# Attention and a quantised layer on one core: exponentials written in runs of 32, V in the matching order, reciprocals stored by heads

## What was changed

`exponentials` writes each row so that 32 neighbouring scores land side by side, where before four neighbours were written far apart; the quarter that a key falls into is now its 32-wide stretch within the tile of keys, where before it was its number modulo 4. `copy_vT` writes the transposed V in the matching order of keys, so its target is now strided. `save_inverse` stores the reciprocals with the heads outermost, so each stored piece is one 4-byte value, and `scale_out` reads `inv_b` and walks `ps_o` in the order in which both lie in memory, writing `o_sb` in stretches of 32. The orders of all engines are changed too; of these only the loop bodies of TensorE and of the DMA queue are shown.

```diff
...
     ("TensorE", "body"): """
-        S7 P5 O1 O2 U1 W0 O3 S8 S9 O4 S10 S11 O5 W1 O6 S12 S13 W2 S14 O7 O8 O9 S15 S16 S17 O10 O11 W3 O12
-        O13 O14 S18 S19 P0' O15 O16 S20 S21 O17 S22 O18 O19 O20 S23 P1' O21 W4 O22 O23 O24 P2' O25 O26 O27
-        P3' O28 S0' U0' O29 O30 O31 W5 S1' S2' O32 S3' P4' O33 O34 O35 W6 S4' S5' O0' W7 S6'""",
+        O0 S6 U1 S7 O1 O2 S8 S9 W0 O3 O4 O5 S10 S11 S12 W1 S13 O6 S14 O7 O8 W2 O9 S15 S16 S17 O10 O11 W3 S18
+        O12 O13 O14 S19 P0' S20 O15 O16 O17 P1' S21 O18 O19 O20 W4 S22 O21 S23 O22 O23 O24 P2' O25 O26 O27
+        P3' O28 O29 W5 O30 O31 U0' P4' O32 S0' S1' O33 O34 O35 W6 S2' S3' S4' W7 S5' P5'""",
...
     ("DMA", "body"): """
-        L2 L3 I1 D5 J1 K0' K1' I2 I3 D6 D7 J2 K2' D8 D9 D10 D11 J3 K3' I4 D12 D13 D14 D15 D16 J4 I5 D17 D18
-        J5 D19 L0' D20 L1' I6 D21 J6 D22 D23 D0' I7 I0' J7 D1' J0' D2' D3' D4'""",
+        I1 D4 D5 I2 J1 K0' J2 K1' D6 D7 D8 D9 I3 D10 D11 K2' J3 K3' I4 D12 D13 D14 J4 D15 L0' D16 D17 D18
+        L1' I5 I6 J5 D19 D20 D21 D22 D23 J6 I7 J7 D0' I0' D1' J0' D2' D3' L2' L3'""",
...
@@ -472,8 +472,8 @@
             def save_inverse(G, t):
                 held(inv_loaded[t % 2], 16 * upto(HALF_TILES, G, t // 2))
                 sp.wait_ge(inv_done, upto(TILES, G, t + 1))
-                dst = inverses[t % 2].rearrange("(q h) -> q h", h=REP)
-                sp.dma_start(dst, row_inv[:, columns_of(t)]).then_inc(inv_saved[t % 2], 16)
+                dst = inverses[t % 2].rearrange("(h q) -> q h", h=REP)
+                sp.dma_start(dst, row_inv[:, columns_of(t)], allow_slow_non_contiguous=True).then_inc(inv_saved[t % 2], 16)
 
             def load_inverse(G, t):
                 held(inv_saved[t % 2], 16 * upto(HALF_TILES, G, t // 2 + 1))
@@ -721,7 +721,9 @@
                 n = 3 * half + 2
                 act.wait_ge(proj_done, upto(PAIRS, g + nxt, n + 1))
                 act.wait_ge(qkT_lo_done, upto(PAIRS, g + nxt, n - 1))
-                nc.scalar.copy(rope_a[:, n % 2, HALF:2 * HALF], ps_s[:, banks["P", n][0], BANK:2 * BANK]).then_inc(vT_copied, 1)
+                to = rope_a[:, n % 2, HALF:2 * HALF].rearrange("d (i k c) -> d i k c", i=KT, c=QUADS)
+                src = ps_s[:, banks["P", n][0], BANK:2 * BANK].rearrange("d (i c k) -> d i k c", i=KT, c=QUADS)
+                nc.scalar.copy(to, src).then_inc(vT_copied, 1)
 
             def copy_v(banks, g, half, nxt):
                 G = g + nxt
@@ -746,11 +748,11 @@
                     act.wait_ge(inv_done, upto(TILES, G, t - 3))
                 act.wait_ge(turned_placed[u % PROB_BUFS], SAVED * upto(TURNS, G, u // PROB_BUFS))
                 act.wait_ge(max_done, NU * G + u + 1)
-                to = prob_unit(u).rearrange("p (c h j k) -> p h j k c", c=QUADS, h=heads, k=QUAD)
+                to = prob_unit(u).rearrange("p (c h j k) -> p h j c k", c=QUADS, h=heads, k=QUAD)
                 for i in range(heads):
                     c = (REP * t + h0 + i) % 16
                     at = i * apart(u) + scores_at(t)
-                    src = ps_s[:, s, at:at + (t + 1) * P].rearrange("p (j k c) -> p j k c", c=QUADS, k=QUAD)
+                    src = ps_s[:, s, at:at + (t + 1) * P].rearrange("p (j c k) -> p j c k", c=QUADS, k=QUAD)
                     nc.scalar.activation(to[:, i], src, ACT.Exp, bias=neg_max[:, c:c + 1],
                                          accum_out=row_sum[:, c:c + 1]).then_inc(exp_done, 1)
 
@@ -1024,10 +1026,10 @@
                 dve.wait_ge(inv_loaded[t % 2], 16 * upto(HALF_TILES, G, t // 2 + 1))
                 dve.wait_ge(oT_lo_done, upto(TILES, G, t))
                 dve.wait_ge(pv_done, upto(NB, G, FIRST_BLOCK[t + 1]))
-                src = ps_o[:, t % OUT_BANKS, :].rearrange("p (a h q) -> p h a q", a=QUADS, h=REP)
-                inv = inv_b[:, t % INV_BUFS, :].rearrange("p (a q h) -> p h a q", a=QUADS, h=REP)
-                nc.vector.tensor_tensor(o_sb[:, :].rearrange("p (h a q) -> p h a q", a=QUADS, h=REP), src, inv,
-                                        ALU.mult).then_inc(o_scaled, 1)
+                to = o_sb[:, :].rearrange("p (h a q) -> p a h q", a=QUADS, h=REP)
+                src = ps_o[:, t % OUT_BANKS, :].rearrange("p (a h q) -> p a h q", a=QUADS, h=REP)
+                inv = inv_b[:, t % INV_BUFS, :].rearrange("p (h a q) -> p a h q", a=QUADS, h=REP)
+                nc.vector.tensor_tensor(to, src, inv, ALU.mult).then_inc(o_scaled, 1)
 
             def add_y(banks, g, t, nxt):
                 if first_step(g) or not isinstance(g, int):
```

More of the change, by code:

```diff
@@ L79 @@
     ("TensorE", "first"): """
-        N0' N1' N2' N3' N4' N5' P0' N6' P1' N7' P2' P3' S0' U0' S1' S2' S3' P4' S4' S5' O0' S6'""",
+        N0' N1' N2' N3' N4' N5' P0' N6' P1' N7' P2' P3' U0' P4' S0' S1' S2' S3' S4' S5' P5'""",
     ("TensorE", "body"): """
-        S7 P5 O1 O2 U1 W0 O3 S8 S9 O4 S10 S11 O5 W1 O6 S12 S13 W2 S14 O7 O8 O9 S15 S16 S17 O10 O11 W3 O12
-        O13 O14 S18 S19 P0' O15 O16 S20 S21 O17 S22 O18 O19 O20 S23 P1' O21 W4 O22 O23 O24 P2' O25 O26 O27
-        P3' O28 S0' U0' O29 O30 O31 W5 S1' S2' O32 S3' P4' O33 O34 O35 W6 S4' S5' O0' W7 S6'""",
+        O0 S6 U1 S7 O1 O2 S8 S9 W0 O3 O4 O5 S10 S11 S12 W1 S13 O6 S14 O7 O8 W2 O9 S15 S16 S17 O10 O11 W3 S18
@@ L85 @@
+        O12 O13 O14 S19 P0' S20 O15 O16 O17 P1' S21 O18 O19 O20 W4 S22 O21 S23 O22 O23 O24 P2' O25 O26 O27
+        P3' O28 O29 W5 O30 O31 U0' P4' O32 S0' S1' O33 O34 O35 W6 S2' S3' S4' W7 S5' P5'""",
     ("TensorE", "last"): """
-        P5 O1 S7 U1 O2 O3 S8 S9 S10 S11 W0 S12 O4 O5 W1 S13 S14 O6 O7 W2 S15 O8 O9 S16 X0 O10 O11 O12 O13
-        O14 S17 S18 S19 W3 X1 S20 S21 S22 O15 O16 O17 O18 S23 W4 O19 O20 X2 O21 O22 O23 O24 O25 X3 O26 O27
-        W5 G0 W6 O28 O29 G1 H0 H1 G2 O30 O31 O32 O33 O34 O35 G3 H2 W7 G4 H3 H4 G5 G6 H5 H6 G7 H7""",
+        S6 O0 U1 S7 O1 O2 W0 S8 S9 S10 O3 O4 O5 S11 S12 S13 W1 O6 O7 S14 O8 O9 S15 W2 S16 S17 S18 O10 O11
@@ L89 @@
+        O12 O13 O14 S19 S20 O15 S21 O16 X0 W3 O17 O18 O19 S22 S23 O20 W4 X1 O21 O22 X2 O23 O24 O25 O26 X3
+        O27 W5 O28 G0 O29 W6 O30 O31 G1 O32 O33 O34 O35 H0 G2 H1 H2 W7 G3 G4 H3 H4 G5 G6 H5 H6 G7 H7""",
     ("ScalarE", "first"): """
-        K0' K1' N0' N1' K2' N2' K3' N3' N4' L0' N5' N6' C0' N7' U0' C1' C2' V0' S0' S1' S2' S3' C3' E0' S4'
-        S5' O0'""",
+        K0' K1' N0' K2' N1' N2' K3' N3' N4' L0' N5' N6' N7' C0' L1' C1' U0' V0' C2' C3' S0' S1' S2' S3' C4'
+        E0' S4' S5'""",
@@ L92 @@
     ("ScalarE", "body"): """
[L93 to L96, removed]
+        E1 E2 U1 L2 L3 V1 O0 C5 S6 E3 E4 E5 S7 S8 O1 K0' K1' S9 E6 E7 S10 E8 S11 O2 E9 S12 S13 E10 S14 E11
+        E12 O3 K2' E13 E14 S15 K3' S16 S17 E15 E16 O4 S18 S19 E17 E18 E19 E20 S20 E21 E22 S21 E23 E24 S22
@@ L97 @@
+        E25 E26 E27 S23 O5 C0' E28 C1' C2' E29 E30 E31 U0' O6 E32 V0' E33 C3' E34 E35 S0' S1' O7 S2' S3' C4'
+        L0' L1' E0' S4' S5'""",
     ("ScalarE", "last"): """
-        L1 E1 C4 S6 E2 E3 E4 U1 L2 L3 V1 C5 S7 S8 S9 E5 O1 S10 E6 b0 E7 E8 S11 O2 E9 S12 S13 S14 E10 E11 E12
-        E13 E14 X0 O3 b1 b2 S15 S16 S17 S18 X1 E15 E16 S19 E17 E18 E19 O4 E20 S20 S21 E21 E22 E23 E24 E25 O5
-        S22 S23 E26 E27 b3 X2 d0 d1 O6 X3 E28 E29 E30 b4 G0 E31 E32 d2 b5 b6 G1 d3 E33 E34 G2 E35 d4 O7 f0
@@ L101 @@
-        f1 d5 G3 b7 G4 d6 f2 d7 G5 G6 f3 f4 G7 f5 f6 f7""",
+        E1 E2 L2 U1 L3 V1 O0 S6 E3 C5 E4 E5 S7 S8 O1 S9 b0 S10 S11 E6 E7 E8 E9 S12 O2 S13 E10 S14 S15 O3 E11
+        E12 S16 S17 E13 E14 E15 b1 S18 b2 E16 E17 E18 S19 X0 E19 O4 S20 S21 E20 E21 S22 E22 E23 E24 b3 O5
+        S23 X1 X2 E25 E26 E27 E28 E29 E30 d0 b4 O6 d1 X3 E31 E32 E33 E34 d2 G0 E35 b5 b6 G1 O7 d3 G2 f0 d4
+        d5 b7 f1 G3 G4 f2 d6 G5 d7 f3 f4 G6 G7 f5 f6 f7""",
     ("VectorE", "first"): """
-        A0' A1' A2' A3' B0' B1' B2' A4' A5' B3' N0' N1' B4' N2' B5' N3' N4' A6' A7' B6' B7' N5' I0' P0' N6'
@@ L104 @@
-        P1' N7' C0' P2' C1' C2' P3' V0' S0' S1' S2' R0' S3' D0' D1' D2' P4' S4' D3' S5' O0' D4' D5'""",
+        A0' A1' B0' B1' A2' A3' B2' A4' A5' B3' B4' B5' N0' N1' N2' N3' N4' A6' I0' N5' A7' B6' B7' P0' N6'
+        N7' P1' C0' P2' C1' P3' V0' C2' S0' P4' D0' S1' S2' D1' S3' R0' D2' C3' D3' S4' S5' C4' D4' R1'""",
     ("VectorE", "body"): """
-        R1 S6 S7 C3 C4 P5 D6 R2 R3 O1 C5 D7 V1 S8 W0 S9 D8 D9 S10 S11 O2 W1 D10 D11 S12 W2 R4 S13 S14 D12
-        D13 O3 S15 S16 D14 D15 S17 R5 D16 D17 S18 S19 O4 D18 P0' R6 S20 D19 W3 S21 S22 D20 D21 O5 S23 P1'
@@ L108 @@
-        D22 D23 R7 C0' W4 P2' C1' O6 C2' P3' V0' S0' S1' D0' W5 S2' S3' D1' R0' D2' D3' P4' O7 S4' W6 S5'
-        D4' O0' D5' W7""",
+        R2 D5 P5 O0 S6 V1 C5 S7 D6 S8 O1 D7 D8 R3 S9 W0 O2 S10 S11 D9 D10 D11 R4 S12 W1 S13 D12 S14 D13 O3
+        D14 S15 W2 D15 S16 S17 S18 D16 D17 O4 S19 D18 D19 R5 R6 S20 W3 P0' D20 P1' S21 O5 S22 S23 D21 D22
+        D23 C0' P2' R7 O6 W4 C1' C2' P3' V0' W5 C3' P4' S0' S1' D0' D1' O7 R0' W6 S2' S3' D2' D3' S4' R1'
+        S5' C4' D4' W7""",
     ("VectorE", "last"): """
```

(32 more changed lines are left out.)

## The program it belongs to

```python
def attn(x, wq, wk, wv, wo):
    xq, xk, xv = x @ wq, x @ wk, x @ wv            # split into heads of 128
    xq, xk = apply_rope(xq), apply_rope(xk)
    scores = einsum('bhqd,bhkd->bhqk', xq, repeat(xk, 4)) / sqrt(128)
    scores = scores + causal_mask
    a = softmax(scores)
    return einsum('bhqk,bhkd->bhqd', a, repeat(xv, 4)).reshape(...) @ wo

x = x + layernorm(attn(layernorm(x), wq, wk, wv, wo))
x = x + layernorm(ffn(layernorm(x), weight, bias))  # 512 x 512, operands rounded to a 4-bit grid
```

## The kernel as it stood

| what | value |
|---|---|
| median of three (lowest to highest) | 1083.26 us (1082.56 to 1084.34) |
| the profiled execution's own time | 1084.87 us |
| its span in the trace | 1083.1 us |
| mean granted clock of TensorE | 0.969 |
| TensorE (PE) busy | 966.8 us, 89% |
| VectorE (DVE) busy | 801.8 us, 74% |
| GpSimd (POOL) busy | 741.3 us, 68% |
| ScalarE (ACT) busy | 643.2 us, 59% |

### Profiler output for the unedited kernel

One profiled execution on the slowest core, in us unless ns is written; L12 is line 12 of the kernel. 1 busy time (PEld: TensorE's weight loads), 2 busy tenths in 40 slices (PEclk: granted clock), 3 DMA queues, 4 the chain that ended last, 5 costly groups with the idle time before them and its releaser, 6 DMA issues.

```text
span 1083.1 us, 16532 instructions
## 1 busy us (share of the span) xinstructions
PE 966.8 (89%) x4528; PEld 760.1 (70%) x4528; DVE 801.8 (74%) x1022; ACT 643.2 (59%) x1053; POOL 741.3 (68%) x574
## 2 busy tenths in 40 slices
PE   3898899999999999899999999999999998766773
PEld 2777678777877777777877787777777776544553
DVE  6777576868677776777686858776777768979885
ACT  3257664777467755776477746775677646546332
POOL 5446676876866685867687686768586766556765
PEclk9989999999999999999999999999999999989897
DMA  5036551555146542665156514653366517333201
GB/s 189 1 84 159 140 145 37 139 160 150 44 114 171 138 96 64 169 153 138 40 143 161 142 44 120 169 144 86 74 166 154 129 45 205 107 87 83 58 20 59
DMA packets 152521, 122.52 MB, mean 113 GB/s; under 512 B 33584, under 2 KB 132144, under 8 KB 152496
## 3 DMA queue, kind: packets, MB, share of 16 engines
q1 hardware_dynamic: 152496, 122.23, 43.9%
HBM read 44.43 MB, written 2.23 MB: 43 GB/s over the span
## 4 chain that ended last, share of the span: by engine, by line
POOL 38%; issue 33%; DVE 11%; PE 11%; DMA 3%; SPq 2%; ACT 2%; POOLq 1%; DVEq 0%; ACTq 0%
POOL pT L862 22%; POOL rope_a L857 6%; POOL oT_lo L867 4%; POOL wqkv_lo L846 3%; PE ps_s L575 3%; PE ps_r L632 2%; POOL wo_lo L850 2%; DVE rounded L1054 2%; SPq L470 1%; DVE prob L1014 1%; DVE neg_max L1010 1%; DVE stats L935 1%; PE ps_s L661 1%; PE ps_s L600 1%; DMA pT<-prob 1%
## 5 line engine op out<-in xcount | busy, mean ns | idle before, releaser
L862 POOL TENSOR_TENSOR pT<-pT,pT_hi 128x512 fp32r<-128x512 f32 x288 | 389.0, 1373 | 179.6 <-ACT pT_hi L764 178.6
L754 ACT ACTIVATE prob<-ps_s,neg_max 128x128 f32<-128x128 f32 (+7 forms) x256 | 325.0, 1318 | 102.1 <-DVE neg_max L1010 84.0
L764 ACT CAST pT_hi<-pT 128x512 fp32r<-128x512 f32 x288 | 171.9, 619 | 149.9 <-PE ps_o L619 119.2
L1014 DVE STREAM_TRANSPOSE prob<-prob 128x768 f32<-128x768 f32 (+4 forms) x192 | 184.4, 969 | 67.6 <-ACT prob L754 67.0
L1010 DVE TENSOR_REDUCE neg_max<-ps_s 128x2 f32<-128x256 f32 (+5 forms) x192 | 177.8, 942 | 37.4 <-PE ps_s L604 36.7
L600 PE MATMUL ps_s<-kT_hi,qT_hi 128*128 128x512 f32 (+3 forms) x384 | 145.7, 379 | 24.3 <-ACT prob L754 19.7
L617 PE MATMUL ps_o<-pT_hi,v_hi 128*128 128x512 f32 x288 | 126.1, 438 | 28.9 <-DVE o_sb L1029 19.3
L867 POOL TENSOR_TENSOR oT_lo<-o_sb,oT_hi 128x512 fp32r<-128x512 f32 x64 | 90.3, 1411 | 79.3 <-ACT oT_hi L770 79.3
L602 PE MATMUL ps_s<-kT_hi,qT_lo 128*128 128x512 f32 (+3 forms) x384 | 134.3, 350 | 0.0
L601 PE MATMUL ps_s<-kT_lo,qT_hi 128*128 128x512 f32 (+3 forms) x384 | 134.3, 350 | 0.0
L575 PE MATMUL ps_s<-xT_hi,wqkv_hi 128*128 128x512 f32 x384 | 124.6, 406 | 0.0
(11 more groups left out here) (95 smaller groups left out, 1627.5 us busy)
## 6 DMA issues: line engine op xcount, KB each, us to landing
pT<-prob SPq DMA_DIRECT2D x192, 128.0 KB, 2.7
pT<-prob SPq DMA_DIRECT2D x192, 96.0 KB, 2.4
inv_b<-inverses SPq DMA_DIRECT2D x64, 256.0 KB, 3.6
pT<-prob SPq DMA_DIRECT2D x128, 112.0 KB, 2.5
pT<-prob SPq DMA_DIRECT2D x128, 80.0 KB, 2.2
stage<-in_L_attn_wq_dram SPq DMA_DIRECT2D x32, 256.0 KB, 3.0
stage<-in_L_attn_wo_dram SPq DMA_DIRECT2D x64, 128.0 KB, 2.6
pT<-prob SPq DMA_DIRECT2D x64, 64.0 KB, 2.1
```

Source lines behind the costliest of these rows:

```text
L754: nc.scalar.activation(to[:, i], src, ACT.Exp, bias=neg_max[:, c:c + 1], accum_out=row_sum[:, c:c + 1]).then_inc(exp_done, 1)
L764: nc.scalar.copy(by_quad(pT_hi[:, b % HI_BUFS, :]), pT_block(b).bitcast(F32)).then_inc(pT_hi_done, 1)
L862: nc.gpsimd.tensor_tensor(block, block.bitcast(F32), by_quad(pT_hi[:, b % HI_BUFS, :]).bitcast(F32), ALU.subtract).then_inc(pT_lo_done, 1)
L1014: nc.vector.transpose(prob_unit(u), prob_unit(u)).then_inc(prob_turned, 1)
```

## Expected

The prediction took TensorE, with slack, to bound the loop. Shorter latency and fewer stalls would save about 3 us per body, 7 x 3 = 21 us, with nothing for the ends: 1062 us, between 1042 and 1085.

## Timing with the edit

The kernel now needs 17.0% more time.

The changed kernel takes 1267.66 us (median of four, 1260.65 to 1268.69) against 1082.91 us, a ratio of 1.170 (95% interval 1.165 to 1.174): slower by about 185 us. The profiled execution spans 1258.8 us.

A forecast was written before the change was run, and what follows sets the result against it.

The forecast's parts named there:

- The strongest way to the other side: DMA queue: 512 reciprocal pieces land late, delaying pT transfers; scaling's 36.5 us idle doubles, half on path, 1101 us; slower 0.18.
- The exponentials lose about 130 of ScalarE's 643 us: ScalarE: 256 exponentials, written in runs of 32, fall from 2136 ns to near 1.1 to 1.2 us each.
- 64 of them save about 25 us of VectorE: VectorE: 64 scalings of 1068 ns, against 673 ns for a plain pass, gain from reading both operands in order.
- The strided copy of V: Copy of V in the matching key order: adds perhaps 0.5 us in 16 places, hidden.
- About 3 us per body, so 21 us: Loop's seven bodies: shorter latency from scores to bank release and product with V, fewer stalls; 7 x 3 = 21 us.
- The slack: TensorE in the loop: about 10 us of each 116.8 us body, 70 us in seven, is waiting.
- TensorE alone bounds the loop: Loop: TensorE is the bound, with slack; ScalarE and VectorE aren't, so their savings count mostly as shorter latency.

## Looking back

### Why the prediction was wrong

The forecast was 1062 us, 1042 to 1085 us; the kernel takes 1267.66 us against 1082.91 us before.

**The main cause** is the store of the reciprocals in pieces of 4 bytes. With this store (and the scaling that goes with it) alone in the kernel before, the time was 1244.34 us; with it alone put back in the changed kernel, 1089.05 us. Each of the 64 stores writes 512 neighbouring 4-byte values to 2 KB of DRAM. They landed 6.6 to 11.2 us after their issue (median 8.2 us), where the old ones of 128 pieces of 16 bytes took 2.2 us; a store of the same pattern that was added for the purpose took 10.3 us (8.0 to 14.8 us). The queue issues in order and holds for the landing before it issues the load of the reciprocals: 212.1 us of such holds after, 5.2 us before. What stands behind comes late. With the store alone in the kernel before, ScalarE's split of the placed exponentials waited 139.5 us for its data (27.1 us before) and the scaling 113.7 us for the reciprocals (36.5 us before). In the changed kernel these waits are 242.2 and 114.6 us, and a body takes 140.2 us instead of 116.8 us; but part of these waits belongs to the rest of the change, for with the store put back they are still 124.8 and 68.3 us.

**"The strongest way to the other side": the right mechanism, mis-sized, and the step that failed.** The prediction named the store in 512 pieces, its late landing and the queue behind it. It priced this at a doubling of the 36.5 us that the scaling stood idle for the reciprocals, half of it on the path, 18 us, which gives 1101 us, and a chance of 0.18 for slower. Measured, the store alone cost 162 us. The prediction carried over only the wait that was there already: the idle time for the reciprocals tripled, and the wait of the split for transfers to `pT`, which it named without a price, became the largest of the DMA waits. No row priced a store of 4-byte pieces, so the term was a guess, and it decided the sign.

**Neither busy DMA engines nor the hold alone explain it.** While a store was outstanding, from 631 to 636 us, the DMA engines' share was 0.00, and four transfers issued right behind the store, whose packets had moved, let their reader go only at 636.76 us. The Trainium skill, "DMA: Bandwidth & Descriptors", section "Queues, rings and completion order", says that a transfer's semaphore increment lands only after every earlier write of the same DMA engine. The trace agrees with those four transfers, held back by the store ahead of them. It shows more than that: with a store of this pattern added to the kernel with the old store, a store of the reciprocals issued 0.44 us ahead of the added one landed only after 10.5 us as well. That added store, for which nothing in its group waits, cost 258 us (1089.05 to 1346.72 us), while the queue's holds for the reciprocals grew by 66 us (31.2 to 97.4 us). Behind another store of the changed kernel, packets of the transfers to `pT` are under way and hardly move (a DMA share of 1.46 at 28 GB/s from 678 to 680 us), and over the span the packets took 598 us (47.5% of 1258.8 us) instead of 475 us (43.9% of 1083.1 us). So how the loss divides between late signals, slow packets and holds isn't shown.

**It is many 4-byte writes side by side.** The Trainium skill, "DMA: Bandwidth & Descriptors", section "Specifications", says that below 512 bytes the DMA reads, modifies and writes. The runs are finer than that: with the added store's 512 pieces of 4 bytes laid 512 bytes apart the landing fell to 3.1 us and the time to 1141.89 us, and with 512 neighbouring pieces of 16 bytes to 3.5 us and 1153.08 us. So neither the number of pieces nor their 4 bytes alone make the 10 us; it takes both the 4 bytes and the close neighbours. Why such a store lands so late isn't shown. Nor is it shown which part of an added store costs the 53 to 64 us that remain in these two kernels.

**"The exponentials lose about 130 of ScalarE's 643 us": right.** One of 1024 elements went from 2136 to 1110 ns (forecast 1.1 to 1.2 us), the 256 together took 187.8 us instead of 325.0 us, and ScalarE was 115.6 us less busy.

**"64 of them save about 25 us of VectorE": right.** The scaling went from 68.3 to 43.6 us. By the listing only `ps_o` is now read in order; `inv_b` is read in stretches of 32, and 681 ns is still next to the 673 ns of a plain pass. The strided copy of V was forecast to add 0.5 us a time; it takes 578 ns where it took 587 ns. By the listing it is the copy's source that is strided, not its target.

**"About 3 us per body, so 21 us": wrong.** With the exponentials in runs alone the kernel took 1082.35 us, a ratio of 1.000 (0.998 to 1.002). The slack was over-counted: a count of products gave 10 us of waiting in a body of 116.8 us, but from 400 to 917 us TensorE was busy for 497.4 of 517 us, which leaves 4.4 us a body, as far as the modelled ends of the products tell. That TensorE alone bounds the loop isn't shown either: in the kernel before, the chain of work that ended last ran 38% of the span on GpSimd and 11% on TensorE. And TensorE's wait for exponentials did fall, from 19.7 to 9.7 us, without moving the end, while ScalarE's waits for row maxima rose from 84.0 to 111.2 us. The forecast took a wait's total as time to be won. What the faster scaling would bring without the late store wasn't tried.

**The new orders** were given no gain in the sum. With short exponentials and the old store, the kernel with new orders took 1089.05 us and the one with old orders 1082.35 us. So they cost 6.7 us. The late store cost 162 us with the old orders and scattered exponentials (1082.5 to 1244.34 us), and 179 us with the new orders and short ones (1089.05 to 1267.66 us).

**TensorE's clock takes its part.** The 4528 products take 1012.5 us instead of 966.8 us, at a mean granted clock of 0.923 instead of 0.969. One stretch of the kernel after, with the columns of the windows (us, PE busy, PEld, DVE, ACT, POOL, granted clock, DMA share, GB/s):

```profile
642.00:644.00 2.00, 0.00 (x0) 0.00 (x0) 1.99 (x4) 0.94 (x2) 0.25 (x1) 1.00 0.34 106
644.00:646.00 2.00, 1.27 (x7) 0.88 (x8) 1.96 (x4) 1.30 (x3) 2.00 (x2) 0.95 0.58 190
646.00:648.00 2.00, 2.00 (x7) 1.38 (x7) 1.13 (x2) 1.55 (x4) 2.00 (x3) 0.50 0.46 75
648.00:650.00 2.00, 2.00 (x7) 1.57 (x7) 1.66 (x3) 1.94 (x6) 2.00 (x2) 0.69 1.64 121
650.00:652.00 2.00, 2.00 (x15) 1.79 (x14) 2.00 (x3) 0.00 (x0) 1.71 (x2) 1.00 0.88 58
```

TensorE did nothing from 642 to 644 us; in the next three stretches the granted clock was 0.95, 0.50 (the 1.2 GHz level, seven products in 2 us) and 0.69, and from 650 us on again 1.00 (2.4 GHz). The 46 us by which the busy time grew are a part of the 176 us of the span; with the store put back it was 965.3 us at a clock of 0.961, so they go with the store. How many of them lengthen the path isn't shown.

### What to carry to other kernels

Read a store's pieces as well as its bytes: a 2 KB store that turns from 16-byte to 4-byte neighbours can cost more than all that the new layout saves, and in a queue that issues in order, what follows lands late with it. When a change touches a small transfer, price first what is queued behind it. And before a shorter instruction on an engine with spare time is given a price, read in the window of the loop how busy the bounding engine is: 497.4 of 517 us left little to win, whatever the waits' totals say.

### What the hardware showed unexpectedly

- Landing of a store to DRAM, median from issue: 128 pieces of 16 bytes side by side 2.2 us; 512 of 16 bytes side by side 3.5 us; 512 of 4 bytes, 512 bytes apart, 3.1 us; 512 of 4 bytes side by side 10.3 us. In one case of the last, from 645 to 653 us, the profile shows the DMA engines at 0.00; behind another, from 678 to 680 us of the changed kernel, at 1.46 with 28 GB/s.
- Transfers issued behind such a store can signal no earlier than the store, though their packets have moved: four of them, issued from 626.15 to 628.63 us, let their reader go at 636.76 us. Even a store of 16-byte pieces issued 0.44 us ahead of such a store landed after 10.5 us, where 2.2 us was the median without it.
- ScalarE's exponential takes (2136 - 488) / 896 = 1.84 ns an element when neighbours are written far apart, and (1110 - 365) / 896 = 0.83 ns in runs of 32; a two-operand pass of VectorE over 512 elements takes 1068 ns when one operand is read at every fourth element and the other in stretches of 32, and 681 ns with the first in stretches of 32 and the other in order.
